# Q and k stacks built by matmuls, 64-row score matmuls, and plain row maxima in a five-block hybrid network

## The diff under test

The parts stay in SBUF, three of them and not six slots. A TensorE matmul with a 0/1 selector as weights puts each part into its slots: six matmuls of 256 columns (three parts, two lanes) build a q stack, and six a k stack, for each pair of heads, in PSUM. ScalarE copies the q stack out, VectorE copies the k stack and adds the rows of ones. Each pair is built just ahead of its scores. There is one q stack; each head's score matmul contracts 64 rows (0 to 63 or 64 to 127). The key differences and their lines are gone: all row maxima are VectorE reductions of PSUM over both banks. GpSimd writes the selectors once, after the Mamba block, and the fixed orders of the engines are new.

```diff
-        q_stack = lambda s, par: ar(s, (ATT["QS"], MOE1["H"])[par], LANE_PAIRS * T, BF16)...
+        q_stack = lambda s: ar(s, ATT["QS"], LANE_PAIRS * T, BF16)...
+        half = lambda par: slice(64 * par, 64 * par + 64)
...
-        def split_copies(c, s, at, n, name, keys):
...
-            a.copy(to[:, 3:5, :], to[:, greater, :])
-            a.copy(to[:, 5, :], to[:, places[0], :]).then_inc(c.raises(name), 1)
...
-        def stack_y(c, s, diff):
...
-                parts_out(c, s, slots(s, at, n), into, landed)
...
-                    nc.sync.wait_ge(k.sem(landed), k.nth(landed, 16))
...
-                gather_stack(c, s, into, to)
+        def build(c, s, b, a2, at, n, name, keys):
+
+            for part in range(PARTS):
                 for k in c.lanes():
+                    pe.wait_ge(k.sem(name), k.past(name, PARTS - 1 - part))
+                for of in range(LANES):
+                    last = pe.matmul(bank(s, b)[:, of * n:(of + 1) * n], selector(s * LANE_PAIRS + a2, keys, part),
+                                     parts_of(of, at, n)[:, part, :], start=part == 0 and of == 0,
+                                     stop=part == PARTS - 1, skip_group_check=True)
+            return last
...
+            build(c, s, 0, a2, QP, TL, "q_parts", 0).then_inc(c.raises("q_built"), 1)
...
+            build(c, s, 1, a2, KP, TL, "k_parts", 1).then_inc(c.raises("k_built"), 1)
+
+        def stack_s(c, s, a2):
+            yield
+            a.wait_ge(c.sem("q_built"), c.nth("q_built"))
+            a.copy(q_stack(s)[:, a2, :], bank(s, 0)[:, :]).then_inc(c.raises("q_stacked"), 1)
+
+        def stack_v(c, s, a2):
...
+            v.wait_ge(c.sem("k_built"), c.nth("k_built"))
+            v.tensor_scalar(k_stack(s)[:, a2, :], bank(s, 1)[:, :], ones_rows[:, 2:3], None, ALU.add).then_inc(c.raises("k_stacked"), 1)
...
         def row_max_t(c, s, arg):
...
-                    last = pe.matmul(bank(s, 2 * k + par)[:, 0:n], q_stack(s, par)[:, a2, qt * P:(qt + 1) * P],
-                                     k_stack(s)[:, a2, 0:n], start=True, stop=not causal)
-                    if causal:
+                    last = pe.matmul(bank(s, 2 * k + par)[:, 0:n], q_stack(s)[half(par), a2, qt * P:(qt + 1) * P],
+                                     k_stack(s)[half(par), a2, 0:n], start=True, stop=not causal)
+                if causal:
+                    for par in range(2):
...
-        def row_max_diff_t(c, s, arg):
-        def row_max_diff_s(c, s, arg):
-        def row_max_diff_v(c, s, arg):
...
         def attend_t(c, s, arg):
...
-                        last = pe.matmul(bank(s, par)[:, 0:T - q0], k_stack(s)[:, a2, kt * P:(kt + 1) * P],
-                                         q_stack(s, par)[:, a2, q0:T], start=True, stop=not causal)
+                        last = pe.matmul(bank(s, par)[:, 0:T - q0], k_stack(s)[half(par), a2, kt * P:(kt + 1) * P],
+                                         q_stack(s)[half(par), a2, q0:T], start=True, stop=not causal)
...
+        def combine_p(c, s, arg):
...
+            g.memset(selectors, 0.0).then_inc(setup["zeroed"], 1)
...
+                        last = g.tensor_copy(to[:, :, at:at + HD], by_pair[:, :, h, :])
```

More of the change, by code:

```diff
@@ L42 @@
 SLOTS = len(Q_SLOTS)
+PARTS = 3
 NSTACK = SLOTS * HD
+SHIFT = (Q_SLOTS.index(2) - K_SLOTS.index(2)) * HD
+SELECT = 4 * P + P + SHIFT
 def layout(sections):
@@ new lines @@
+        "101113131313131301212131012121212123232320202122010000001101000110001001110000000000000000000000010001010100101010110110"
+        "100011101111111111111000110100100101111000011011102202220202010303010103010201101010101010101313131313131323213232320021"
+        "010111000000111111010100011111111110011100110001101110100000010110101111011111111000100000000000000000010111101101100101"
+        "100110101000111001010101010101010101010101010101010101010110101001011111100000000010010110011001111101010101011100000100"
@@ new lines @@
+        "001000011111111000000011111110010101010110222222123232222333333333322323233011001101000100000100000101111110101010001000"
+        "000001110101111111111110100010110110001100110101010100110011010010010100011111100110000101111110101001011100000011110001"
+        "001011010011100110101010100101100100001000011111111000000011111110010101010110222222123232222333333333333232322101010100"
+        "1011011111011000000",
+    "scalar":
+        "021010001011101010100100001301231121230012310230231132123010011011010110010100111100011111000000100011011001100110011101"
+        "302111111111111010000000000000000000000000111111111110110110102130010010101011110000001111110101000111111111100000000111"
+        "110100000010011011010101010110100010101100100001101010101010101010010110101010111010120130011011001123001100101101101100"
+        "000110110110010111000100000001111110000100111110101010101001101010101010101010100101101010101011010100110101001010100000"
+        "11010101010101001010101011010111101012013011010010132110011001100111001001010101101010010010011010101010110",
@@ new lines @@
+    "tensor":
+        "010100110101000013231132123020012323231123322301010011001100110110001100111100111100110000001100110011000111000111011100"
+        "101111110000011101111111111110100000000000000000000000000000000110011111111111110100011111110101001100010001111100001000"
+        "111111110000000011111110110010000111111111111110010100000000001111111101000000000010011101110100110011001100110011001010"
+        "101010111001000001100010101101000110011101111110100110000000011001110011001010011010011010011010011010011010011001011111"
+        "010101001110010011011100100110011011100110011100000001110111100011001011111000001000000100000111011011111100000001011111"
+        "111001001001010110110001011010101001100110110000011111001101010010110011010011010011010011010011010010011101101010110001"
+        "101110001000101010100100111001110001110010110000011001101000110100101100101100101100101100101100010110111111010101001100"
+        "1101101000111100110011100011101001100010101010101110010110010001010010110101010101010111011000",
@@ L191, in schedule @@
     linear = [("norm", 0), ("linear", 0), ("project", ("lin_Wo", "lin_bo", 1.0, "X"))]
-    retention = [("norm", 0), ("ret_in", 0), ("stack", 0)]
-    retention += [("ret_pair" if p else "ret_pair_first", p) for p in range(LANE_PAIRS)]
+    retention = [("norm", 0), ("ret_in", 0), ("stack", 0), ("stack", 2), ("ret_pair_first", 0), ("stack", 1)]
+    retention += [("ret_pair", 1), ("stack", 3), ("ret_pair", 2), ("ret_pair", 3)]
     retention += [("ret_out", 0), ("project", ("ret_Wo", None, 0.5, "X"))]
     def attention(causal):
[L197 to L200, removed]
+        stacks = [("stack", a2) for a2 in range(LANE_PAIRS)]
+        largest = [("row_max", (a2, causal)) for a2 in range(LANE_PAIRS)]
+        part = stacks[:2] + [largest[0], stacks[2], largest[1], ("max_split", (0, causal)), stacks[3], largest[2]]
+        part += [("max_rows_first", 0), largest[3], ("max_split", (1, causal)), ("max_rows", 1)]
         kinds = ("attend_first", "attend_turn2")
@@ L351, in network @@
         mhalf = sb("mhalf", [P, NL])
+        ones_rows = sb("ones_rows", [P, 3])
         X = [sb(f"X{s}", [P, NL, P]) for s in range(LANES)]
@@ L890, in gram_v @@
                 v.tensor_copy(sel8b[:, :], const("sel8")[0:3 * E, :])
+                by_half = I.rearrange("p (h n) -> p h n", h=2)[:, :, NSTACK:NSTACK + 3]
+                yield from c.after(v.tensor_reduce(ones_rows[:, 0:2], by_half, AXX, ALU.add))
+                v.tensor_tensor(ones_rows[:, 2:3], ones_rows[:, 0:1], ones_rows[:, 1:2], ALU.add).then_inc(setup["ones_rows_ready"], 1)
             v.tensor_reduce(b1_sum(s), b1, AXX, ALU.add).then_inc(c.raises("consts_ready"), 1)
@@ L989, in combine_v, with chosen_slots, selector @@
             v.scalar_tensor_tensor(flat(X[s]), lane_bank(s, 2), 0.5, flat(X[s]), ALU.mult, ALU.add).then_inc(c.drains(2), 1)
+        selectors = Wt[:, W_AT["W_in"][0]:W_AT["W_in"][0] + HP * SELECT // 2]
+        select = selectors.bitcast(BF16).rearrange("p (a n) -> p a n", a=HP)
+        def chosen_slots(keys, part):
+            if part == 2:
+                return select[:, :, 4 * P:SELECT], SHIFT, (K_SLOTS.index(2),)
+            order = K_SLOTS if keys else Q_SLOTS
+            at = (2 * keys + part) * P
+            return select[:, :, at:at + P], 0, tuple(n for n in range(SLOTS) if order[n] == part)
+        def selector(pair, keys, part):
+            if part == 2:
+                at = 4 * P + (SHIFT if keys else 0)
+            else:
+                at = (2 * keys + part) * P
+            return select[:, pair, at:at + P]
+        def combine_p(c, s, arg):
+            if s:
+                return
+            yield
+            for k in c.lanes():
+                g.wait_ge(k.sem("mixed"), k.nth("mixed"))
+            g.memset(selectors, 0.0).then_inc(setup["zeroed"], 1)
+            yield
+            g.wait_ge(setup["zeroed"], 1)
```

(156 more changed lines are left out.)

115 lines of the change are left out of this document (30 added, 85 removed).

## The computation

```python
q, k, v = heads(x @ Wq), heads(x @ Wk), heads(x @ Wv)     # 16 heads, 8 features each
scores = q @ k.T * 8 ** -0.5                               # masked above the diagonal in the latent attention only
context = softmax(scores) @ v
y = context @ Wo + bo
# retention: (q @ k.T * 8 ** -0.5 * decay) @ v, with rotary q and k and no softmax
```

## Where the time went without the edit

| | us |
|---|---|
| median of 3 runs | 841.18 |
| lowest and highest run | 840.88 and 889.5 |
| profiled execution's own time | 834.41 |
| its span (slowest core; the eight: 824.0 to 832.6) | 832.6 |

### Its profile

The page is one execution under the profiler, slowest core; times in us unless marked ns, Lnnn a source line. Parts: engine busy times, 40 slices in busy tenths (PEclk is TensorE's granted clock), DMA queues, the critical chain, the costliest instruction groups (busy, mean ns, idle before and its releaser), DMA issues.

```text
span 832.6 us, 10637 instructions; the slowest of 8 cores (824.0 to 832.6 us)
## 1 busy us (share of the span) xinstructions
PE 603.8 (73%) x3600; PEld 410.7 (49%) x3600; DVE 435.3 (52%) x1462; ACT 435.8 (52%) x841; POOL 136.4 (16%) x107
## 2 busy tenths in 40 slices
PE   4696777767985799364277879995468717786996
PEld 2455666743774377253132128983233413214996
DVE  3845688759685868746375033237380428205114
ACT  3459999711750264501367848544018427884752
POOL 1702688810001002101200000003000300000000
PEclk9655799998996789766578998998589959998999
DMA  9902224200000000310410000002200050000000
GB/s 274 313 6 70 82 82 103 70 1 1 1 1 0 0 2 13 103 63 1 143 47 4 1 1 1 2 1 82 95 3 2 1 176 15 3 1 0 1 1 14
DMA packets 26205, 36.98 MB, mean 44 GB/s; under 512 B 4568, under 2 KB 19304, under 8 KB 25768
## 3 DMA queue, kind: packets, MB, share of 16 engines
q1 hardware_dynamic: 24728, 24.27, 9.3%
q10 hardware_dynamic: 1424, 12.04, 4.5%
HBM read 28.68 MB, written 7.47 MB: 43 GB/s over the span
## 4 chain that ended last, share of the span: by engine, by line
PE 46%; DVE 20%; ACT 10%; POOL 8%; issue 8%; DMA 6%; SPq 2%; ACTq 0%; DVEq 0%; POOLq 0%
POOL arena L806 7%; PE bank L2037 7%; PE bank L2024 6%; PE bank L1875 5%; PE bank L1160 4%; PE bank L1852 4%; DVE arena L1788 4%; ACT arena L1919 3%; PE bank L1170 3%; DVE arena L1751 2%; DMA parts<-arena 2%; DMA arena<-parts 2%; DMA arena<-diffs 2%; PE bank L1770 2%; SPq L1453 1%
## 5 line engine op out<-in xcount | busy, mean ns | idle before, releaser
L449 POOL TENSOR_TENSOR small<-small,mhalf 128x2 f32<-128x2 f32 x30 | 21.1, 706 | 621.1 <-DVE small L436 620.9
L1919 ACT ACTIVATE arena<-bank 128x1024 f32<-128x1024 f32 (+3 forms) x96 | 83.3, 919 | 18.6 <-PE bank L1852 12.1
L806 POOL TENSOR_TENSOR arena<-arena 128x1024 f32<-128x1024 f32 x32 | 74.9, 2365 | 54.4 <-DVE arena L799 54.4
L799 DVE TENSOR_TENSOR_SCAN arena<-arena,bank 128x1024 f32<-128x1024 f32 x32 | 71.5, 2274 | 23.3 <-PE bank L746 15.8
L2053 ACT ACTIVATE arena<-bank,weights 128x256 f32<-128x256 f32 x128 | 56.8, 478 | 46.4 <-PE bank L2024 45.7
L1770 PE MATMUL bank<-arena 128*128 128x256 bf16 x256 | 41.4, 302 | 44.7 <-DMA arena<-diffs 33.8
L2024 PE MATMUL bank<-arena,weights 128*128 128x256 f32 x256 | 69.6, 401 | 2.5 <-ACT arena L2053 2.5
L2037 PEld LDWEIGHTS bank<-weights,arena 128*128 128x128 f32 x512 | 65.7, 191 | 6.5 <-issue 3.5
L2037 PE MATMUL bank<-weights,arena 128*128 128x128 f32 x512 | 66.8, 274 | 2.5 <-DVE arena L2067 2.5
L1788 DVE CUSTOM_DVE_ANT_0 arena<-bank,arena 128x256 f32<-128x256 f32 x128 | 46.9, 420 | 36.1 <-ACT arena L1779 35.4
L1852 PE MATMUL bank<-arena 128*128 128x512 bf16 (+3 forms) x192 | 53.8, 367 | 15.5 <-ACT arena L1919 15.2
(11 more groups left out here) (320 smaller groups left out, 1179.6 us busy)
## 6 DMA issues: line engine op xcount, KB each, us to landing
arena<-rows_dram SPq DMA_DIRECT2D x32, 256.0 KB, 3.1
weights<-in_wts ACTq DMA_DIRECT2D x1, 6612.0 KB, 33.6
parts<-arena SPq DMA_DIRECT2D x16, 384.0 KB, 3.1
arena<-parts SPq DMA_DIRECT2D x32, 192.0 KB
consts<-in_consts ACTq DMA_DIRECT2D x1, 1256.5 KB, 15.4
weights<-in_wts ACTq DMA_DIRECT2D x1, 1032.0 KB, 13.8
arena<-in_tables SPq DMA_DIRECT2D x8, 128.0 KB, 2.2
weights<-in_wts ACTq DMA_DIRECT2D x1, 960.0 KB, 10.4
```

What stands on the lines that cost most here:

```text
L799: v.tensor_tensor_scan(ar(s, RING + 2048 + 1024 * (n % 3), 1024), ar(s, RING + 1024 * (n % 2), 1024), product(s)[:, :], 0.0, ALU.mult, ALU ...
L806: g.tensor_tensor(BX(s, n), BX(s, n), CB(s, n).unsqueeze(1).to_broadcast([P, 2, T]), ALU.mult).then_inc(c.raises("state_c"), 1)
L1919: a.activation(quad_probs(s, kt, two, n), both_banks(s, 0, n), ACT.Exp, scale=SCORE_SCALE).then_inc(c.drains(1), 1)
```

## Timing with the edit

New time over old: 0.9625, so faster.

The kernel after takes 808.07 us, median of 4 runs (806.51 to 809.43), against 841.03 us before. The ratio is 0.9625, with a 95% interval from 0.9579 to 0.9671: 3.7% faster, about 31 us. The forecast was 828 us, range 814 to 846. The time of the kernel before drifts (838.0 us when it was measured again beside the first experiments), so each kernel is compared by its ratio to runs of the kernel before beside it. In some runs one die was slower at a lower granted clock, and the ratios leave those out.

What follows compares the result with a forecast made beforehand. Bounds, in turn: the stacks' DMA round trip, VectorE in the row maxima, the TensorE and ScalarE hand-over in attention. Full attentions +13, causal -8, retention -9, overlap -11, selectors +2: -13, so 828 us, range 814 to 846.

Steps and rivals of the forecast that it cites:

- The round trip and its price: Retention and three attentions: removing the stacks' DMA round trip saves about 12 us at each; k copies add 4 to 5.
- The plain maxima: Both full attentions: 32 reductions, about 37 us, replace 64 that overlap to 22; extra 15 us on the path in each.
- the 22 us: Old row maxima of a full attention: 64 reductions of 420 ns, 27 us, which overlap to 22.
- The stages that the change does not touch: Norm behind GpSimd's selectors: may be delayed by 2 us.
- The 64-row matmuls: Three attentions: two heads' score matmuls on separate row halves, if simultaneous, make ScalarE wait less: minus 11 us.
- The way to the other side: Attentions: halves do not overlap and VectorE holds up the next pair's stacks; takes back 11 us, adds some 8: 847 us.

## Review

### Why the prediction was wrong

The main cause of the measured 3.7% is the build of the stacks on TensorE, which takes the DMA round trip off the path. With every other tested part of the change in place and DMA still building the stacks, the kernel took 1.0070 times the time before; with the build as well it took 0.9625. That is some 37 us, of which 28 lie in retention and the three attentions. These two kernels also differ in the order of the lanes behind the Mamba block, which was not tried apart from the build. The three other parts, plain maxima, 64-row matmuls and the Mamba block's order, about cancel each other.

The prediction was 828 us, 13 us faster in one sum; 31 us were measured. Point by point:

- The round trip and its price. The prediction had the saved transfers, less the copies and builds that replace them, at 33 us net for the four stages. Measured 28 us. The front of the first full attention, from its norm to its first maximum, went from 27.4 to 12.7 us and the second's from 25.5 to 13.4; the causal one's, where rotary projections stand ahead of the build, only from 26.7 to 19.0. From the first build to the first maximum of the first full attention 4.2 us passed, where an estimate of 3 stood for the first build and its copies, and a k copy took 747 ns and not 0.6 us. The mechanism was right and the size near; but in the first full attention 2.8 us of the gain came behind the maxima, by a higher granted clock (0.96, 0.89 without the build), which the prediction did not have.
- The plain maxima, and here the sum failed. The prediction said that reductions of 37 us replace maxima that overlap to 22, so that 15 us for each full attention lie on the path, 30 in all. With plain maxima alone put into the kernel before, the two full attentions grew by 6.9 and 8.7 us, the whole by 1.66%. The mis-sized term is the 22 us, the stride of one instruction times 64. The old maxima took 28.6 us from first to last: VectorE was busy for 25.16 of them, with other small work among the maxima, and waited for 3.4. With plain maxima the stage took 38.5 us, 9.9 more and not 15. The front also got 1.6 us shorter, as there were no difference stacks to wait for, and the sum had no term for that. The row of this stretch that the prediction read said 32.60 us with 26.05 of VectorE in it. That VectorE would be the bound was right: in the kernel after it is busy for 42.20 of 44.50 us.
- The stages that the change does not touch, the second step that failed. The prediction gave them 2 us more, for the selectors, and the new fixed order of the lanes no term. They became 10.5 us shorter. The new order in the Mamba block, put alone into the kernel before, made it 0.8% faster: GpSimd's idle time before the scan's products fell from 54.4 to 44.8 us.
- The 64-row matmuls. The prediction had 11 us, 4 for each full attention and 2 to 3 for the causal one. Alone in the kernel before they gave 0.76%, 6 us (3.5 us in the three stages): the pairs do overlap (0.39 us a pair; 0.60 with both on the same rows), but the granted clock fell, in the maxima from 0.86 to 0.50. The maxima of the full attentions got no longer by it, but the causal attention lost 3.1 us, 1.4 of them behind its maxima (medians of the eight cores), where the clock fell to 0.85 from 0.91 or more.
- The way to the other side. The prediction said 847 us if the halves do not overlap and VectorE holds up the stacks. With both matmuls of a pair on the same rows the kernel took 845.28 us. That the times agree is chance: 19 us were to be lost from 828, and some 38 were lost from 808, with a lower clock besides the lost overlap.

Taken together, the build gave 5 us less than forecast and the 64 rows 5 less, while the plain maxima cost 14 us less and the untouched stages were 12 us better. The last two outweigh the first two, which is why the time fell below the range.

The rows of after, the plain maxima most of all, also bear on a sentence of the Trainium skill, page "TensorEngine Tiling (Array Packing)", section "PSUM Bottleneck": tiling speeds up TensorE but not the reading of PSUM. The trace agrees: VectorE's 1215 ns for each pair of banks set the pace, with 2.4 us of idle time in all before the 72 reductions.

Open: how the order's worth outside the Mamba block divides (5.5 us by the two traces; 20 us with the old order put back wherever the code is the same, seams included), and how much of the build's whole worth comes by the granted clock. Its mean was 0.79 in both kernels with DMA stacks and 64 rows and 0.86 in after; no run changed the clock alone.

### What to carry to other kernels

Take the length of a stage from its own stretch, first to last instruction on the slowest core, and not from the stride of its costliest instruction: here 22 us of strides stood for a stage of 28.6, and a plainer, longer instruction on one engine cost less than the difference of the sums. A transfer with TensorE at 0.00 beside it is worth most of its length at the front when the replacement can be built piece by piece, but the other pieces come back as work of the next stage: the first maximum came 12.3 us sooner, and the maxima took 6.3 us more. And a diff that rewrites a static order of two lanes can change stages whose code it leaves alone, by 10.5 us here; give that its own term.

### What was not expected of the hardware

- Two 64-row matmuls of 512 columns on separate halves of the rows took 0.39 us together at full clock; on the same rows 0.60.
- The same score matmuls on 64 rows in place of 128 ran at another clock: through the first full attention's maxima in the kernel with DMA stacks the granted clock was 0.86 with 128 rows and 0.50 with 64. With the stacks built by 128-row matmuls between them, in the kernel after, it was 0.77, and 0.95 in the exponentials.
- With both 64-row matmuls of a pair on the same rows, the clock in the exponentials was 0.76, and they took 45.8 us in place of 34.2. What sets the level was not tried.
